# Layer norm in token rows, unread matmuls in the delta memory's waits, and a window mask from 32 rows

### What is the reference?

```python
def ffn_layer(x, g, bln, W1, b1, W2, b2):          # inside the 6 windowed layers
    mu = x.mean(-1, keepdims=True)
    var = ((x - mu) ** 2).mean(-1, keepdims=True)
    xn = (x - mu) / jnp.sqrt(var + 1e-05) * g + bln
    hg = xn @ W1 + b1
    a, gate = jnp.split(hg, 2, -1)
    return a * jax.nn.gelu(gate, approximate=False) @ W2 + b2
...
    mask = (it < jb) | (it > jb + w) | (jb == -1)   # local_attention, windows of 32
    sim = jnp.einsum('bhwie,bhwje->bhwij', bq, bk2) * QK_SCALE
    sim = jnp.where(mask, -jnp.finfo(sim.dtype).max, sim)
    attn = jax.nn.softmax(sim, -1)
...
    def ut_body(i, A):                              # delta memory, chunks of 64 tokens
        row = A[..., i, :]
        new_row = row + jnp.einsum('bhnj,bhnjk->bhnk', row, A)
        return A.at[..., i, :].set(new_row)
    A = jax.lax.fori_loop(1, C, ut_body, A)
...
    def chunk_step(S, xs_i):
        rk_i, wk_i, v_i, wkc_i = xs_i
        attn = rk_i @ jnp.swapaxes(wk_i, -1, -2) * L_mask[None]
        attn = jnp.where(causal, attn, 0.0)
        v_new = v_i - wkc_i @ S
        o_i = rk_i * decay_exp[None] @ S + attn @ v_new
        S_new = chunk_total[None] * S + jnp.swapaxes(wk_i * dw[None], -1, -2) @ v_new
        return (S_new, o_i)
```

### Which lines change?

Three edits. (1) The norm ahead of the feed-forward part: the four 128x128 blocks of a sequence are transposed to rows of tokens, ScalarE copies them out, VectorE takes mean and variance with `bn_stats` and `bn_aggr`, GpSimd forms -mean * rstd after the chain of roots, ScalarE normalises the four blocks with scale and bias by row, and TensorE transposes the rows back; the centring matmul and the variance matmuls go (the last sequence of a stage keeps the old way). (2) In the delta memory, bfloat16 matmuls of 128x128x512 that nothing reads are put ahead of TensorE's waits: 4 ahead of most level and solve products, 2 ahead of most state and value steps, 3 ahead of each step of the last sequence. (3) For tiles other than the first of a sequence, each mask matmul reads 32 rows (`each_b`, four identities of 32 side by side) rather than 128; the two of a tile read rows 0 to 31 and 64 to 95.

```diff
--- before.py
+++ after.py
@@ -143,7 +143,7 @@
@@ -300,8 +304,9 @@
 
             def scores(B):
                 for a in range(2):
-                    nc.tensor.matmul(ps_s[:, a, :], ident_b[:],
-                                     spread(mask[:, min(B.t, 1), :], 1, [P, HEADS // 2, KEYS]),
+                    rows = slice(DH * a, DH * a + WIN) if B.t else slice(0, P)
+                    nc.tensor.matmul(ps_s[:, a, :], (each_b if B.t else ident_b)[rows, :],
+                                     spread(mask[rows, min(B.t, 1), :], 1, [WIN if B.t else P, HEADS // 2, KEYS]),
                                      start=True, stop=False, skip_group_check=True)
                 for p in range(PAIRS):
                     for w in range(WINS):
...
@@ -392,8 +397,10 @@
                     elif s.C:
                         pe.wait_ge(act_xt, s.C.n + 1)
                     pe.wait_ge(dve_y, s.cen.m + 1)
-                    nc.tensor.matmul(ps_f[:], centre[:], Z[:, s.cen.col:s.cen.col + SEQ], start=True,
-                                     stop=True).then_inc(pe_cen, 1)
+                    for t in range(TILES):
+                        last = nc.tensor.transpose(ps_f[:, t * P:(t + 1) * P], Z[:, s.cen.col + t * P:s.cen.col + (t + 1) * P],
+                                                   ident[:])
+                    last.then_inc(pe_cen, 1)
                 if s.gate:
                     pe.wait_ge(dve_xn, s.gate.m + 1)
...
@@ -407,12 +414,6 @@
                     merge(layer, parity, quarters[1])
                 elif s.bc:
                     broadcast(s)
-                if s.cen:
-                    pe.wait_ge(act_cen, s.cen.m + 1)
-                    for t in range(TILES):
-                        last = nc.tensor.matmul(ps_f[:, t:t + 1], xn_sq[:, t * P:(t + 1) * P], mean_col[:],
-                                                start=True, stop=True, skip_group_check=True)
-                    last.then_inc(pe_var, 1)
                 if s.gate:
                     gate(s.gate, 1)
                 if s.up:
...
@@ -436,10 +437,9 @@
                 if s.bias():
                     layer, parity = s.bias()
                     pe.wait_ge(dve_bias, layer + 1)
-                pe.wait_ge(dve_var, s.bc.m + 1)
-                pe.wait_ge(pool_rstd, s.bc.m + 1)
+                pe.wait_ge(act_rows, s.bc.m - run + 1)
                 for t in range(TILES):
-                    last = nc.tensor.transpose(ps_f[:, t * P:(t + 1) * P], rstd[:, t:t + 1].broadcast_to([P, P]), ident[:])
+                    last = nc.tensor.transpose(ps_f[:, t * P:(t + 1) * P], rows_x[:, t, :], ident[:])
                 last.then_inc(pe_bc, 1)
 
             def gate(f, i):
...
@@ -600,8 +600,14 @@
                 if s.cen:
                     f = s.cen
                     act.wait_ge(pe_cen, f.m + 1)
-                    nc.scalar.activation(xn_sq[:], ps_f[:], ACT.Square)
-                    nc.scalar.activation(xn[:], ps_f[:], ACT.Copy).then_inc(act_cen, 1)
+                    nc.scalar.activation(rows_x[:].rearrange("p t d -> p (t d)"), ps_f[:], ACT.Copy).then_inc(act_cen, 1)
+                if s.bc:
+                    f = s.bc
+                    act.wait_ge(pool_shift, f.m - run + 1)
+                    for t in range(TILES):
+                        last = nc.scalar.activation(rows_x[:, t, :], rows_x[:, t, :], ACT.Identity,
+                                                    bias=shift[:, t:t + 1], scale=rstd[:, t:t + 1])
+                    last.then_inc(act_rows, 1)
                 if s.gate:
                     gate(s.gate, 0)
                 if T:
...
@@ -707,8 +713,7 @@
 
             def normal(f):
                 dve.wait_ge(pe_bc, f.m + 1)
-                nc.vector.scalar_tensor_tensor(xn[:], xn[:], vec[:, f.parity, 0:1], ps_f[:],
-                                               ALU.mult, ALU.mult).then_inc(dve_xn, 1)
+                nc.vector.tensor_scalar(xn[:], ps_f[:], vec[:, f.parity, 0:1], None, ALU.mult).then_inc(dve_xn, 1)
 
             def hidden(f, i):
                 dve.wait_ge(pe_up, f.m * FFB + i + 1)
...
@@ -758,11 +763,23 @@
                     hidden(s.up, 1)
                 if s.cen:
                     f = s.cen
-                    dve.wait_ge(pe_var, f.m + 1)
-                    nc.vector.tensor_scalar(sumsq[:, 2 * HEADS:NORMS, 0], ps_f[:, 0:TILES], EPS, 0.5,
-                                            ALU.add, ALU.mult).then_inc(dve_var, 1)
+                    dve.wait_ge(act_cen, f.m + 1)
+                    for t in range(TILES):
+                        last = nc.vector.bn_stats(stats[:, t, :], rows_x[:, t, :])
+                    last.then_inc(dve_stats, 1)
+                    dve.wait_ge(dve_stats, f.m - run + 1)
+                    if not T:
+                        nc.vector.memset(warm_in[:], 0.0)
                 if T:
                     sum_squares(T, 1)
+                if s.cen:
+                    for t in range(TILES):
+                        last = nc.vector.bn_aggr(moments[:, t, :], stats[:, t, :])
+                    last.then_inc(dve_moments, 1)
+                    dve.wait_ge(dve_moments, f.m - run + 1)
+                    nc.vector.tensor_scalar(neg_mean[:], moments[:, :, 0], -1.0, None, ALU.mult)
+                    nc.vector.tensor_scalar(sumsq[:, 2 * HEADS:NORMS, 0], moments[:, :, 1], EPS, 0.5,
+                                            ALU.add, ALU.mult).then_inc(dve_var, 1)
                 if s.chain is not None:
                     if T:
                         dve.wait_ge(dve_ss, T.n * 2 + 2)
...
@@ -857,6 +874,8 @@
                     nc.gpsimd.tensor_tensor(inv_norm[:], newton[:], y, ALU.mult).then_inc(
                         pool_newton if k < NEWTONS - 1 else pool_inv, 1)
                     y = inv_norm[:]
+                if bc and bc is not final:
+                    nc.gpsimd.tensor_tensor(shift[:], neg_mean[:], rstd[:], ALU.mult).then_inc(pool_shift, 1)
                 pool.wait_ge(pool_inv, chain + 1)
 
             def normalise(A, which):
...
@@ -1622,6 +1641,16 @@
                 nc.tensor.matmul(ps[:, 5 + k % 3, :], w_betaT[:, k % 2, :], xn[:, k // 2 * SEQ:(k // 2 + 1) * SEQ],
                                  start=True, stop=True).then_inc(pe_bt, 1)
 
+            def fill(pair_of_banks, n):
+
+
+                for _ in range(n):
+                    nc.tensor.matmul(ps[:, 2 * pair_of_banks, :], ident_b[:], spread(mask[:, 1, :], 1, [P, 512 // KEYS, KEYS]),
+                                     start=True, stop=True, skip_group_check=True)
+
+            def fill_next(b, name, n):
+                fill(ring_use(b, name) % 2, n)
+
             def turn_reads(b):
                 pe.wait_ge(dve_rk, b + 1)
                 if b == 0:
...
@@ -1732,6 +1761,7 @@
                             last = gram_turned(nxt, t, q)
                     last.then_inc(pe_g, 1)
                 if b is not None:
+                    fill_next(b, "X1", 4)
                     pe.wait_ge(dve_tt, (NL + 1) * (b + 1))
                     pe.wait_ge(dve_r, b + 1)
                     for t in range(TILES):
...
@@ -1833,6 +1865,8 @@
                 else:
                     n, part = divmod(at, 2)
                     if n < CHUNKS:
+                        if product not in ("W0", "T0"):
+                            fill(1 - ring_use(b, product) % 2, 2)
                         if part == 0:
                             state_step(b - 1, n)
...
@@ -1867,6 +1901,8 @@
 
             def levels(b):
                 for l in range(NL):
+                    if b == 0 and l or l > 1:
+                        fill_next(b, f"W{l}", 4)
                     if l == 0:
                         pe.wait_ge(pool_t, b + 1)
...
@@ -1881,6 +1917,8 @@
                             if l == 0 and b:
                                 turn_solution(b - 1)
                         between(b, f"W{l}", k)
+                    if b == 0 or l:
+                        fill_next(b, f"T{l}", 4)
                     pe.wait_ge(dve_v, NL * b + l + 1)
                     pe.wait_ge(dve_tt, (NL + 1) * b + l + 1)
...
@@ -1898,7 +1936,9 @@
                 solve_and_gram(b, b + 1 if b + 1 < BATCH else None)
             turn_solution(BATCH - 1)
             for n in range(CHUNKS):
+                fill(ring_use(BATCH - 1, "X2") % 2, 3)
                 state_step(BATCH - 1, n)
+                fill(ring_use(BATCH - 1, "X2") % 2, 3)
                 value_step(BATCH - 1, n)
             output(BATCH - 1)
 
...
@@ -2277,9 +2318,13 @@
                 nc.vector.tensor_copy(mask[:], mask_in[:]).then_inc(ready, 1)
                 nc.vector.tensor_scalar(centre[:], ident[:], 1.0 / DIM, None, ALU.subtract).then_inc(ready, 1)
                 nc.vector.memset(mean_col[:], 1.0 / DIM).then_inc(ready, 1)
-                dve.wait_ge(ready, 7)
-
-        consts = dict(ident=ident, ident_b=ident_b, mask=mask, eps=eps, one=one, centre=centre,
```

(29 more changed lines are left out.)

### What does the profiler show before the change?

The page is one execution under the profiler, slowest core; times in us unless marked ns, Lnnn a source line. Parts: engine busy times, 40 slices in busy tenths (PEclk is TensorE's granted clock), DMA queues, the critical chain, the costliest instruction groups (busy, mean ns, idle before and its releaser), DMA issues. The chain is left out here.

```text
span 4303.1 us, 129046 instructions
## 1 busy us (share of the span) xinstructions
PE 3987.6 (93%) x55760; PEld 2564.9 (60%) x55760; DVE 3015.4 (70%) x3477; ACT 2091.1 (49%) x2591; POOL 2732.1 (63%) x3481
## 2 busy tenths in 40 slices
PE   8999979999999999999977776899999999999997
PEld 4333446666666666666646663566666666666664
DVE  1576167888878888888744333788888788888884
ACT  2455235555555555555521111465555555555553
POOL 0000078888878888788724223888888788787883
PEclk9899989999999999999985556999999999999999
DMA  0000010000000000000000001000000000000000
GB/s 18 1 1 1 0 70 21 12 8 31 2 28 12 27 12 2 17 2 2 2 8 4 4 4 60 2 12 12 7 21 8 12 12 8 21 8 2 2 2 11
DMA packets 14548, 52.54 MB, mean 12 GB/s; under 512 B 3856, under 2 KB 6288, under 8 KB 10768
## 3 DMA queue, kind: packets, MB, share of 16 engines
q1 hardware_dynamic: 13968, 44.13, 2.9%
HBM read 36.78 MB, written 7.34 MB: 10 GB/s over the span
## 5 line engine op out<-in xcount | busy, mean ns | idle before, releaser
L837 POOL TENSOR_TENSOR w_qk<-w_turned 128x1024 f32<-128x1024 f32 x384 | 907.2, 2363 | 53.6 <-DVE w_turned L678 52.1
L285 PE MATMUL w_ps_qk<-w_w_qk,ZT 128*128 128x512 f32 x1536 | 761.3, 619 | 59.4 <-DVE w_turned L678 35.8
L329 PEld LDWEIGHTS w_ps_y<-w_px,w_w_vo 128*128 128x128 f32 x6144 | 747.5, 193 | 79.7 <-issue 77.1
L329 PE MATMUL w_ps_y<-w_px,w_w_vo 128*128 128x128 f32 x6144 | 790.8, 277 | 3.6 <-DVE ZT L689 2.5
L866 POOL TENSOR_TENSOR w_qk<-w_qk,w_inv_norm 128x1024 f32<-128x1024 f32 x384 | 723.0, 1905 | 0.0
L548 ACT ACTIVATE w_squares<-w_ps_qk 128x1024 f32<-128x1024 f32 x384 | 392.9, 1023 | 598.3 <-PE w_ps_qk L285 598.3
L671 DVE TENSOR_TENSOR w_turned<-w_ps_qk,w_rot_l 128x1024 f32<-128x1024 f32 x384 | 469.7, 1223 | 278.7 <-ACT w_squares L548 255.9
L874 POOL TENSOR_TENSOR w_probs<-w_probs,w_row_inv 128x1024 f32<-128x1024 f32 x192 | 365.2, 1902 | 383.6 <-DVE w_row_inv L732 383.0
L285 PEld LDWEIGHTS w_ps_qk<-w_w_qk,ZT 128*128 128x128 f32 x1536 | 286.3, 196 | 378.6 <-issue 331.1
L552 ACT ACTIVATE w_px<-w_ps_w 128x1024 f32<-128x1024 f32 x384 | 378.1, 1021 | 221.8 <-PE w_ps_w L321 221.8
L682 DVE TENSOR_REDUCE w_sumsq<-w_squares 128x16 f32<-128x1024 f32 x384 | 458.3, 1194 | 0.0
(11 more groups left out here) (273 smaller groups left out, 5961.1 us busy)
## 6 DMA issues: line engine op xcount, KB each, us to landing
w_w_qk<-in_w_qk SPq DMA_DIRECT2D x12, 1024.0 KB, 4.9
kept_w_vo<-w_w_vo SPq DMA_DIRECT2D x6, 1024.0 KB, 4.9
w_w_vo<-kept_w_vo SPq DMA_DIRECT2D x6, 1024.0 KB, 5.0
w_w<-in_w SPq DMA_DIRECT2D x12, 384.0 KB, 3.1
w_w_vT<-in_w_vT SPq DMA_DIRECT2D x6, 512.0 KB, 5.8
w_w_o<-in_w_o SPq DMA_DIRECT2D x6, 512.0 KB, 7.8
w_w<-in_w SPq DMA_DIRECT2D x12, 192.0 KB, 3.1
XT<-in_x SPq DMA_DIRECT2D x1, 1024.0 KB, 4.8
```

Of the source, the lines that this page charges most:

```text
L285: last = nc.tensor.matmul(ps_qk[:, c, :], Z[:, T.col:T.col + P], w_qk[:, T.parity, cols], start=True, stop=True)
L329: last = nc.tensor.matmul(ps_y[:, D.t * P:(D.t + 1) * P].rearrange("p (w q) -> p w q", q=WIN), w_vo[:, D.parity, h, p, :], px[:, D.odd, :, ...
L837: nc.gpsimd.tensor_tensor(qk[:, T.odd, which, :], turned[:, which, 0, :], turned[:, which, 1, :], ALU.add).then_inc(pool_add, 1)
```

### How long did it take before?

| engine | busy us | share of the span | instructions |
|---|---|---|---|
| PE (TensorE matmul) | 3987.6 | 93% | 55760 |
| PEld (TensorE weight load) | 2564.9 | 60% | 55760 |
| DVE (VectorE) | 3015.4 | 70% | 3477 |
| ACT (ScalarE) | 2091.1 | 49% | 2591 |
| POOL (GpSimd) | 2732.1 | 63% | 3481 |

### Did it help?

Change in run time: -0.36%.

The kernel after takes 4272.51 us (median of 12 runs, 4256.68 to 4283.16), the one before 4283.29 us in the same sessions (4273.6 to 4298.62). The ratio is 0.9964, 95% interval [0.9951, 0.9976]: about 15 us faster. The forecast was 135 us.

What follows compares the result with a forecast made beforehand. TensorE was taken to bound the windowed stages, busy 49.21 of 50 us, and to run at 1.2 GHz in the delta memory. The sum was 4280 - 75 - 60 = 4145 us, range 4070 to 4215.

Steps and rivals of the forecast that it cites:

- norm and mask together: Windowed stages: of 118 us off TensorE about 75 expected, since VectorE gains the statistics and ScalarE four short passes.
- a higher clock in the delta memory: Delta memory: unread matmuls ahead of TensorE's waits raise its clock above 1.2 GHz; 60 us counted.
- Norm, 1.6 us per sequence off TensorE: Windowed stages: four transposes at 0.13 us replace 2.15 us of centring and variance per sequence; 75 us for 46 sequences.
- Mask, two matmuls side by side: Windowed stages: a tile's two 32-row mask matmuls overlap on different row groups, saving 0.3 us on 144 tiles, 43 us.
- Delta memory, the other matmuls 110 us shorter: Delta memory: 270 us of matmuls lose about 110 us if the clock stays up; waits lengthened by fillers take back 40 to 50.
- the clock's worth from two stretches of 2 us: Delta memory: 170 matmuls went in 2 us when 2.4 GHz was granted, against 71 at the lower level.

### Why was the prediction wrong?

It forecast 135 us less: 75 from the windowed stages (norm and mask together) and 60 from a higher clock in the delta memory. The direction was right. The timed runs give about 15 us, ratio 0.9964 [0.9951, 0.9976], and the norm alone gives as much (0.9963 [0.9946, 0.998]). So 120 us are missing, half in each place, and there are two main causes.

In the windowed stages it is VectorE's order. The norm in token rows takes 1.05 us off the step in which TensorE centred and squared, but puts the statistics on VectorE ahead of the row maximum of the scores. In the next step the exponential comes late, ScalarE's copy of queries behind it too, and TensorE waits for that copy: 36.8 us over the kernel, against 10.6 before. With the norm alone, 0.57 (first stage) and 0.30 us (second) of the 1.05 us are handed back. Moving bn_stats alone into an earlier wait of VectorE left the wait for the copy at 34.8 us (ratio 0.9945 [0.9916, 0.9974]), because a small tensor_scalar behind it then stood 1.02 us until GpSimd's addition ended. With the two small tensor_scalar operations replaced by reductions as well, the wait for the copy fell to 10.9 us and the ratio to 0.986 [0.9835, 0.9885], some 60 us under before, where 75 were forecast. That run leaves out the addition of eps and the half, so its values of the norm differ: it shows what the wait costs and is no kernel to use.

In the delta memory it is that the fillers kept the clock up only part of the time, and cost what that gave. With the fillers alone the granted clock rose from 0.57 to 0.77, the fillers were busy 88 us, the other matmuls lost 61 us and idle time 33 us, and the kernel measured 0.9999 [0.9986, 1.0013]: nothing.

Step by step:

- Norm, 1.6 us per sequence off TensorE, 75 us in all: the busy time did go (5.2 us of transposes for 17.3 us of matmuls in 500 us), but the step gave 1.05 us and not 1.6. The variance matmuls had filled time in which TensorE now waits about 0.14 us for ScalarE's copy of the gathered product before the mask, and matmuls that overlapped their neighbours by 0.1 to 0.2 us each were counted at full length.
- Norm and mask together cut from 118 to 75 us, since VectorE gains the statistics: this named the right engine, but about 100 us had to go and not 43. What it lacked was the order. VectorE is busy 80% of a windowed stretch, so there seemed to be room, but its new work (0.86 us of bn_stats, 0.37 of bn_aggr and two small operations) stood in front of the row maximum that all of the next step hangs on, which then began 1.3 us after its scores were ready.
- Mask, two matmuls side by side, 0.3 us on 144 tiles, 43 us: they do run side by side (0.39 us for the pair, not 0.59), but start 0.1 us later behind the full-width matmul ahead of them. The Trainium skill, "TensorEngine Tiling (Array Packing)", section "Key Properties", says that a change of tiling mode drains TensorE; the 0.1 us of the trace fits that, and no run sets it apart from another cause. Of the 0.11 us that a step has left, the step with the down product loses its share to a wait for VectorE. The mask alone measured 1.0005 [0.9988, 1.0021]: nothing.
- Delta memory, the other matmuls 110 us shorter if the clock is kept up, 40 to 50 us taken back by the fillers: of the fillers' 88 us, 33 fell into waits, so 55 us were taken back, near the forecast. The other matmuls lost 61 us and not 110. This is the term that was mis-sized, and it leaves 6 us.

The step of that term that failed is the clock. The forecast noted that it may rise only part of the time, but took off no more than 10 us for that (110 less 40 to 50, counted as 60). The other matmuls were busy 308.9 us at a mean granted clock of 0.57, 248.0 at 0.77 (the fillers alone) and 222.2 at 0.86 (twice the fillers). With the two levels 0.5 and 1.0, a mean of 0.77 is the upper level for 54% of the stage. An estimate from the traces of before, after and both doses of fillers, each kind's mean time at the upper level times its count, gives some 208 us if the clock had stayed there throughout: about 100 us less, near the 110 forecast (which took the stage as 350 us with 270 of matmuls; as cut here it is 407 with 309). But even twice the fillers did not bring that clock, and with them the kernel measured 1.0079 [1.0055, 1.0102].

The forecast had read the clock's worth from two stretches of 2 us, 170 matmuls at the upper level and 71 at the lower. These were different matmuls: 150 of the 170 belong to the 32x32 products, 64 of the 71 to the 64x32 ones. Another stretch of before at the lower level, with 88 of the 32x32 products in it, holds 120:

```profile
2446.00:2448.00 2.00, 2.00 (x120) 1.67 (x103) 0.54 (x2) 0.00 (x0) 2.00 (x1) 0.50 0.00 0
```

Like with like, the first and last of these lines at the lower level and the two between at the upper:

```profile
2261.53 1.61 PE L1863 MATMUL a_ps<-a_V,a_TT 32*32 32x32 f32 x128 [1.32 <-DVE a_V L2125]
...
2282.98 2.23 PE L1851 MATMUL a_ps<-a_T,a_M_T 64*64 64x32 f32 x128
...
2287.02 1.34 PE L1863 MATMUL a_ps<-a_V,a_TT 32*32 32x32 f32 x128
...
2295.68 3.64 PE L1851 MATMUL a_ps<-a_T,a_M_T 64*64 64x32 f32 x128 [1.11 <-ACT a_T L1966]
```

128 records of the 32x32 products took 1.61 us at the lower level and 1.34 at the upper, those of 64x32 3.64 and 2.23 us. So the clock's worth depends on the kind: a sixth for the first and more than a third for the second. The two stretches overstated it, but the 110 us that the forecast took from them was not far off; the part of the time at the upper level was.

The parts add up: 0.9999 for the fillers, 1.0005 for the mask and 0.9963 for the norm make 0.9967, beside 0.9964 measured. The run without the late row maximum (ratio 0.986) won more over the change than the medians of its steps show: 0.78 and 0.49 us on 23 steps each are 29 us, and added up over all 46 such steps of the two traces they are 33 us shorter, while 0.9964 - 0.986 of 4285 us is 44 us, with intervals of some 5 and 11 us to either side. The rest was not traced to a step. Whether fewer fillers, or fillers in other places, would pay was not measured.

### What carries over to other kernels?

Before moving work to an engine that has room on average, find what stands behind it in that engine's order, and put it where the engine waits anyway; in a loop that passes from engine to engine, a late maximum can cost most of what the matmuls that went had saved. Price fillers as work: they pay only if the matmuls around them get faster by more than the fillers are long, so compare the same product at both clock levels, and ask for how much of the time they will keep the clock up. And an operation on four elements can cost a microsecond if it has to wait for another engine's long one; look at its longest and median length beside its shortest.

### What did the runs show of the hardware?

- A float32 tensor_scalar of VectorE on 128x4 elements in SBUF took 0.17 us when GpSimd's large tensor_tensor was about to end, and 1.02 us (median of 46) when that had about 1 us left; in 44 of the 46 it ended within 0.03 us of GpSimd's. A tensor_reduce of the same size in the same place took 0.16 us. The Trainium skill, "SBUF — State Buffer", section "SBUF: two separate sides", says that VectorE in a two-port mode and GpSimd hold one port pair in turn, each for a whole instruction; the trace agrees. The Trainium skill, "VectorE: DVE Perf Modes", section "The perf-mode tier table", has float32 tensor_scalar at 2x and tensor_reduce at 1x only, and by the two together the reduction has no need of the pair; 157 ns against 1022 ns agree.
- TensorE's granted clock in the delta memory was 0.57 of full speed with 24% of the time idle and mostly small products in the rest. 262 unread bfloat16 matmuls of 128x128x512 brought it to 0.77 or 0.79, 524 to 0.86, with TensorE busy 86% of the time. 128 records of 32x32 products with 32 columns took 1.61 us at the lower level and 1.34 at the upper, as many of 64x64 with 32 columns 3.64 and 2.23 us.
- Two bfloat16 matmuls of 32 rows in different row groups took 0.39 us for the pair against 0.59 us for two of 128 rows, but by the profile's modelled ends the first of them started only 0.07 us before the full-width matmul ahead of it ended, where a full-width one started 0.16 us before.
